# Expert loop of a two-layer block: one TensorE signal a step, stages two, five and eight steps apart, PSUM banks in rotation

### Which function is being tuned?

```python
def _mlp(x, gw, uw, dw):
    return jax.nn.silu(x @ gw.T) * (x @ uw.T) @ dw.T
...
x = hidden_states.reshape(B * S, H)            # 2048 tokens, H = 128, inner width I = 88
rw = _route(x, gate_w, gate_bias)              # weights of the 8 kept experts, 0 elsewhere
expert_out = jax.vmap(lambda gw_, uw_, dw_: _mlp(x, gw_, uw_, dw_))(Wg, Wu, Wd)
routed = jnp.einsum('eth,te->th', expert_out, rw)
shared = _mlp(x, Sg, Su, Sd)
out = (routed + shared).reshape(B, S, H)
```

### What does the change do?

The four signals of a step (`xt_ready`, `gu_ready`, `th_ready`, `d_ready`) become one, `step_done`, given with the last matmul of the step. The order in a step is now DN, q or k, TH, x, GU. TH lies five and DN eight steps behind x, in place of four and six. A step uses three banks, one for DN and TH, one for x, one for GU, and the next step the three after them, of eight (of seven in the last 16 steps, where bank 7 is left to q and k). `hm` and `hmT` have four buffers each. Stores of a group of four blocks are issued right behind the load that follows eight steps later, and the queue's order around the halves and at the end goes with that.

```diff
-    AHEAD = 12
-    GU, TH, DN = 2, 4, 6
+    AHEAD = 16
+    GU, TH, DN = 2, 5, 8
+    RING = 4
...
-        hm = sb("hm", [P, 2, 2, KI])
-        hmT = sb("hmT", [P, 2, 2, P])
+        hm = sb("hm", [P, RING, 2, KI])
+        hmT = sb("hmT", [P, RING, 2, P])
...
-        def beside_pairs(s):
-            return ps[:, 6 + (s + 1) % 2, :]
+        BESIDE = 7
+        def bank_of(s, u, role):
+            if not isinstance(s, int) or s < EARLY:
+                return (3 * u + "axg".index(role)) % 8
+            if s < NPAIR:
+                return (3 * (s - EARLY) + "axg".index(role)) % BESIDE
+            if s < NPAIR + GU:
+                return {(0, "a"): 6, (0, "g"): 0, (1, "a"): 1, (1, "g"): 2}[s - NPAIR, role]
+            return 4 + (s - NPAIR - GU) % 3
+        def pair_of(s, u, role, at, n):
+            return ps[:, bank_of(s, u, role), at:at + 2 * n].rearrange("p (a m) -> p a m", a=2)
...
             def quad_in(r, body, src, at):
-                sp.wait_ge(xt_ready, body * 8 + (2 * r + 2))
+                sp.wait_ge(step_done, body * 8 + (2 * r + 2))
...
                 for r in range(4):
                     quad_in(r, body, src, at + r)
-                    if r >= 2:
-                        quad_out(r - 2, body, dst, store + (r - 2))
-                    else:
-                        quad_out(r + 2, body - 1, dst, store + (r - 2))
+                    quad_out(r, body - 1, dst, store + r)
...
             for r in range(FLYING):
                 sp.wait_ge(s_sc[1][r], 16 * (TILES[1] * TOP_K // FLYING))
-            quads(BODIES[0] - 1, xq[1], 0, oq[0], QUADS[0] - 4)
-            for r in range(4):
-                quad_in(r, BODIES[0], xq[1], 4 + r)
-                if r >= 2:
-                    quad_out(r - 2, BODIES[0], oq[1], r - 2)
-                else:
-                    quad_out(r + 2, BODIES[0] - 1, oq[0], QUADS[0] + (r - 2))
+            quads(BODIES[0] - 1, xq[1], 0, oq[0], QUADS[0] - 8)
+            quads(BODIES[0], xq[1], 4, oq[0], QUADS[0] - 4)
             with sp.Fori(1, BODIES[1] - 1) as j:
                 q = sp.snap(j * 4)
-                quads(j + BODIES[0], xq[1], q + 4, oq[1], q)
-            for r in range(2):
-                quad_out(r + 2, sum(BODIES) - 2, oq[1], QUADS[1] - 6 + r)
+                quads(j + BODIES[0], xq[1], q + 4, oq[1], q - 4)
+            for r in range(4):
+                quad_out(r, sum(BODIES) - 2, oq[1], QUADS[1] - 8 + r)
             for o in range(2):
                 write_parts(sp, 0, o)
-            sp.wait_ge(d_ready, NT + (BLOCKS[0] + untouched * TILES[1]) // 2)
+            sp.wait_ge(step_done, (BLOCKS[0] + untouched * TILES[1]) // 2 + DN)
...
                 static = isinstance(s, int)
+                act.wait_ge(step_done, s + 1)
                 if not static or DN <= s:
...
-                    act.wait_ge(d_ready, s + (NT - DN + 1))
-                    act.activation(ob[:, quad, 2 * part:2 * part + 2], ps[:, 6 + (u - DN) % 2, 0:2 * M].rearrange("p (a m) -> p a m", a=2),
-                                   ACT.Copy).then_inc(acc_done, 1)
+                    act.activation(ob[:, quad, 2 * part:2 * part + 2], pair_of(s, u, "a", 0, M), ACT.Copy).then_inc(acc_done, 1)
...
                 if not static or TH <= s < NPAIR + TH:
-                    act.wait_ge(th_ready, s + (NT - TH + 1))
...
+                    act.activation(hmT[0:KI, (u - TH) % RING], pair_of(s, u, "a", 2 * M, P)[0:KI], ACT.Copy).then_inc(th_copied, 1)
                 if not static or GU <= s < NPAIR + GU:
-                    act.wait_ge(gu_ready, s + (NT - GU + 1))
...
+                    if not static or s >= GU + 2:
+                        act.wait_ge(hm_ready, s + (NT - GU - 1))
+                    act.activation(sg[:, (u - GU) % 2], pair_of(s, u, "g", 0, I2)[:, :, 0:I], ACT.Silu).then_inc(sg_ready, 1)
...
             def dve_pair(s, u):
                 static = isinstance(s, int)
+                if not static or s < NPAIR:
+                    v.wait_ge(step_done, s + 1)
+                    v.tensor_copy(xbT[:, u % 2], pair_of(s, u, "x", 0, P)).then_inc(x_copied, 1)
                 if not static or GU <= s < NPAIR + GU:
                     v.wait_ge(sg_ready, s + (NT - GU + 1))
...
-                if not static or s < NPAIR:
-                    v.wait_ge(xt_ready, s + 1)
-                    v.tensor_copy(xbT[:, u % 2], ps[:, u % 2, 0:2 * P].rearrange("p (a m) -> p a m", a=2)).then_inc(x_copied, 1)
...
-            def pe_pair(s, u, expert, load=None, beside=None, copied=None):
+            def pe_pair(s, u, expert, load=None, beside=None):
                 static = isinstance(s, int)
+                if static and s >= EARLY:
+                    pe.wait_ge(hm_ready, NT + min(s - TH + 1, NPAIR))
                 if not static or DN <= s:
                     pe.wait_ge(th_copied, s + (NT - DN + 1))
-                    pe.wait_ge(acc_done, s - (DN - 1))
-                    if copied is not None:
-                        copied(s - 1)
                     for a in range(2):
-                        ins = pe.matmul(ps[:, 6 + (u - DN) % 2, M * a:M * a + M], hmT[0:KI, (u - DN) % 2, a],
+                        ins = pe.matmul(pair_of(s, u, "a", 0, M)[:, a], hmT[0:KI, (u - DN) % RING, a],
...
-                    ins.then_inc(d_ready, 1)
...
                     for a in range(2):
-                        ins = pe.transpose(ps[0:KI, 4 + (u - TH) % 2, P * a:P * a + P], hm[:, (u - TH) % 2, a], idf[:])
-                    ins.then_inc(th_ready, 1)
-                if not static or GU <= s < NPAIR + GU:
-                    pe.wait_ge(x_copied, s - (GU - 1))
-                    for a in range(2):
-                        ins = pe.matmul(ps[:, 2 + (u - GU) % 2, I2 * a:I2 * a + I2], xbT[:, (u - GU) % 2, a],
...
-                    ins.then_inc(gu_ready, 1)
+                        ins = pe.transpose(pair_of(s, u, "a", 2 * M, P)[0:KI, a], hm[:, (u - TH) % RING, a], idf[:])
                 if load is not None:
                     load()
+                if not static or TH + 2 <= s < NPAIR + GU:
+                    pe.wait_ge(th_copied, s + (NT - TH - 1))
...
                     for a in range(2):
-                        ins = pe.transpose(ps[:, u % 2, P * a:P * a + P], xin[:, quad, 2 * part + a], idf[:])
-                    ins.then_inc(xt_ready, 1)
+                        ins = pe.transpose(pair_of(s, u, "x", 0, P)[:, a], xin[:, quad, 2 * part + a], idf[:])
+                if not static or GU <= s < NPAIR + GU:
+                    pe.wait_ge(x_copied, s - (GU - 1))
+                    for a in range(2):
+                        ins = pe.matmul(pair_of(s, u, "g", 0, I2)[:, a], xbT[:, (u - GU) % 2, a],
...
+                ins.then_inc(step_done, 1)
...
             def beside_last(s):
-                if s == NPAIR + GU:
+                if s == NPAIR + TH - 1:
                     pe.wait_ge(stack_ready, 1)
-                if NPAIR + GU <= s < NPAIR + TH:
-                    for c in range(2):
-                        max_scores(0, 0, 2 * (s - NPAIR - GU) + c)
+                if NPAIR + TH - 1 <= s < NPAIR + TH - 1 + TB:
+                    max_scores(0, 0, s - NPAIR - TH + 1)
```

More of the change, by code:

```diff
@@ L263, in build @@
         rows_back, comb, summed, s_wk = sem("rows_back"), sem("comb"), sem("summed"), sem("s_wk")
-        xt_ready, x_copied, s_sh = sem("xt_ready"), sem("x_copied"), sem("s_sh")
+        step_done, x_copied, s_sh = sem("step_done"), sem("x_copied"), sem("s_sh")
         gu_ready, sg_ready, hm_ready = sem("gu_ready"), sem("sg_ready"), sem("hm_ready")
@@ L374, in _ @@
                 quad_in(r, 0, xq[0], 4 + r)
-                if r >= 2:
-                    quad_out(r - 2, 0, oq[0], r - 2)
             with sp.Fori(1, BODIES[0] - 1) as j:
                 q = sp.snap(j * 4)
-                quads(j, xq[0], q + 4, oq[0], q)
+                quads(j, xq[0], q + 4, oq[0], q - 4)
             for r in range(FLYING):
                 sp.wait_ge(s_sc[1][r], 16 * (TILES[1] * TOP_K // FLYING))
-            quads(BODIES[0] - 1, xq[1], 0, oq[0], QUADS[0] - 4)
-            for r in range(4):
-                quad_in(r, BODIES[0], xq[1], 4 + r)
-                if r >= 2:
-                    quad_out(r - 2, BODIES[0], oq[1], r - 2)
-                else:
-                    quad_out(r + 2, BODIES[0] - 1, oq[0], QUADS[0] + (r - 2))
+            quads(BODIES[0] - 1, xq[1], 0, oq[0], QUADS[0] - 8)
+            quads(BODIES[0], xq[1], 4, oq[0], QUADS[0] - 4)
             with sp.Fori(1, BODIES[1] - 1) as j:
                 q = sp.snap(j * 4)
-                quads(j + BODIES[0], xq[1], q + 4, oq[1], q)
-            for r in range(2):
-                quad_out(r + 2, sum(BODIES) - 2, oq[1], QUADS[1] - 6 + r)
+                quads(j + BODIES[0], xq[1], q + 4, oq[1], q - 4)
+            for r in range(4):
+                quad_out(r, sum(BODIES) - 2, oq[1], QUADS[1] - 8 + r)
             for o in range(2):
                 write_parts(sp, 0, o)
```

(76 more changed lines are left out.)

### What does the profiler show before the change?

How to read it: one execution, slowest core, us unless ns; L and a number is a source line. 1 busy time by engine, 2 the same in 40 slices (tenths; PEclk the granted TensorE clock), 3 DMA queues, 4 the chain that set the end, 5 groups by cost and what they waited for, 6 DMA issues and landing times.

```text
span 719.2 us, 12452 instructions
## 1 busy us (share of the span) xinstructions
PE 559.1 (78%) x3470; PEld 350.1 (49%) x3471; DVE 486.7 (68%) x1122; ACT 378.0 (53%) x842; POOL 396.2 (55%) x419
## 2 busy tenths in 40 slices
PE   4931970006999989999697799879989999879983
PEld 2330750006999989999575133223223323335552
DVE  5499684003656555776476888689887887769865
ACT  4300420002666656665466777756767777867631
POOL 7330567776656544466568788877839000235542
PEclk9975785556999999999899799989999999999998
DMA  5999751115777757777455335214303210000001
GB/s 187 369 397 260 274 171 44 55 51 161 220 216 222 211 160 201 208 203 205 121 167 173 84 106 158 64 30 141 91 22 100 60 36 1 2 1 0 16 15 30
DMA packets 101861, 94.08 MB, mean 131 GB/s; under 512 B 11014, under 2 KB 86886, under 8 KB 101606
## 3 DMA queue, kind: packets, MB, share of 16 engines
q1 hardware_dynamic: 93630, 76.81, 35.3%
q0 software_dynamic: 8192, 16.79, 7.9%
HBM read 45.92 MB, written 47.19 MB: 129 GB/s over the span
## 4 chain that ended last, share of the span: by engine, by line
POOL 39%; PE 20%; issue 17%; DMA 12%; DVE 9%; ACT 1%; POOLq 0%; DVEq 0%; SPq 0%; ACTq 0%
POOL xd L496 14%; POOL big L511 9%; DMA xd<-xt,idx 7%; POOL arena L511 6%; PE ps L1468 4%; PE ps L1458 4%; DMA big<-od,idx 4%; PE ps L1613 3%; PE ps L1448 2%; POOL arena L525 2%; DVE st L798 2%; POOL arena L523 2%; POOL rstd L448 1%; POOL big L525 1%; DVE arena L1195 1%
## 5 line engine op out<-in xcount | busy, mean ns | idle before, releaser
L496 POOL DMA_INDIRECT xd<-xt,idx x128 | 129.2, 1010 | 84.5 <-issue 59.0
L1078 DVE TENSOR_REDUCE mx<-ps 128x2 f32<-128x1024 f32 x128 | 151.0, 1216 | 31.1 <-PE ps L1448 30.7
L706 ACT ACTIVATE big<-ps 128x512 f32<-128x512 f32 x256 | 141.3, 597 | 50.7 <-PE ps L1458 48.2
L511 POOL DMA_INDIRECT big<-od,idx x80 | 78.7, 983 | 60.1 <-issue 24.2
L1354 PE MATMUL ps<-arena,xbT 128*128 x512 | 101.3, 322 | 0.1
L1364 PE MATMUL ps<-idf,big 128*128 128x128 f32 x256 | 50.5, 280 | 62.5 <-DMA big<-xd 62.5
L1000 DVE TENSOR_TENSOR hm<-sg,ps 128x176 f32<-128x176 f32 x128 | 43.0, 336 | 76.3 <-ACT sg L645 67.3
L1458 PE MATMUL ps<-arena 128*128 128x512 bf16 (+1 forms) x256 | 85.9, 388 | 5.5 <-ACT big L706 4.6
L1004 DVE COPY xbT<-ps 128x256 f32<-128x256 f32 x128 | 53.3, 417 | 53.1 <-PE ps L1364 52.9
L645 ACT ACTIVATE sg<-ps 128x176 f32<-128x176 f32 x128 | 40.6, 317 | 90.2 <-PE ps L1354 86.1
L1448 PE MATMUL ps<-arena 125*128 125x512 bf16 (+1 forms) x256 | 71.8, 394 | 16.9 <-DVE mx L1078 14.2
(11 more groups left out here) (215 smaller groups left out, 878.2 us busy)
## 6 DMA issues: line engine op xcount, KB each, us to landing
xd<-zeros SPq DMA_DIRECT2D x2, 8192.0 KB, 44.6
big<-xd SPq DMA_DIRECT2D x64, 256.0 KB
od<-big SPq DMA_DIRECT2D x64, 256.0 KB, 2.3
arena<-scr SPq DMA_DIRECT2D x96, 96.0 KB
arena<-w_gu SPq DMA_DIRECT2D x1, 5632.0 KB
scr<-places SPq DMA_DIRECT2D x8, 384.0 KB, 3.0
arena<-w_d SPq DMA_DIRECT2D x1, 2816.0 KB
xd<-xt,idx POOLq DMA_INDIRECT x128, 2.2
```

Source lines behind the costliest of these rows:

```text
L496: pool.indirect_dma_start(out=xd[f], out_offset=bass.IndirectOffsetOnAxis(ap=idx[:, t, k:k + 1], axis=0), in_=xt[:, t], in_offset=None).th ...
L511: pool.indirect_dma_start(out=slot[:, k], out_offset=None, in_=od[f], in_offset=bass.IndirectOffsetOnAxis(ap=idx[:, t, k:k + 1], axis=0)). ...
L706: act.activation(ering[:, HG * (mt % 2) + h], ps[:, 4 + h % 2, :], ACT.Exp, scale=SCALE).then_inc(exp_ready, 1)
L1078: v.tensor_reduce(mx[:, k, TB * h + 2 * a:TB * h + 2 * a + 2], ps[:, 2 * a:2 * a + 2, :], AX_X, ALU.max).then_inc(s1_free, 1)
```

### How fast was the old version?

| | |
|---|---|
| median of 3 runs | 722.44 us |
| profiled execution, its time and its span | 721.03 us, 719.2 us |
| busy: PE, DVE, ACT, POOL | 559.1, 486.7, 378.0, 396.2 us |
| granted TensorE clock, mean | 0.896 |
| chain that ended last | POOL 39%, PE 20%, issue 17%, DMA 12%, DVE 9% |
| its largest lines | POOL scatter L496 14%, POOL gather L511 9% and 6% |

### What did the forecast say?

The prediction took GpSimd's chain of waits from 70 to 526 us, not the expert loop, to bound the kernel. It summed 722.4 + 4 + 2 - 2 to about 726.5 us, range 718 to 733.

### Faster or slower?

The kernel now needs 2.3% more time.

The changed kernel takes 739.5 us (median of 10 runs, 736.29 to 741.54), beside 722.52 us for the kernel before (10 runs, 718.15 to 726.99): ratio 1.0234, 95% interval 1.0198 to 1.0271, 17 us slower.

What follows compares the result with a forecast made beforehand.

Steps and rivals of the forecast that it cites:

- the first drain: End of the first half: last pair leaves PSUM about 4 us later, so GpSimd's first gather starts near 282 us.
- a bank of its own for q and k: Separate PSUM bank for q and k near the loop's end: a gain of perhaps 2 us.
- the second drain: Loop's end: q and k parts, last stores and second gather pushed back 3 to 6 us, partly the same 4; booked 2.
- the loop's step was no lever: Expert loop: TensorE nearly saturated at 1.50 us a step; fewer signals and looser waits save an estimated 0.05 us a step.
- the delay passes through GpSimd to the end: Attention waits for GpSimd's sums in turn, so the later gathers reach the kernel's end.
- strongest way to a faster kernel: Last 22 us before 378 paced by TensorE's waits on shared banks: looser rotation takes off 8 us, time about 716 us.

### Why was the prediction wrong?

The main cause: the loop now gives its results up later at both of its ends, and engines that set the end of the kernel wait there. The old kernel with only these two delays put in (GpSimd's first gather 6 us later behind the scatter, the first sequence's q and k parts written four steps of the loop later) took 740.58 us, ratio 1.0245 (1.0179 to 1.0310), as against 1.0234 for the change itself. In it, too, VectorE's normalise met GpSimd's sum (its four instructions took 4.83 us in place of 1.10), so the delays alone can bring that meeting about.

The prediction added up 4 us for the first drain (the first half's last pairs leave the pipeline and are stored, and GpSimd gathers), 2 for the second (the end of the loop), and took 2 off for a bank of its own for q and k: 4 us in all, where 17 were measured. What failed is the sum, not the path: the second drain was taken as partly contained in the first and booked at 2, the meeting of VectorE and GpSimd was not in it, the first drain was sized too small, and the gain did not come.

- **That the loop's step was no lever: right.** The prediction gave the step a saving of about 0.05 us, by an estimate. Within a pass of eight steps it stayed at 1.48 us. But at the start of each pass the changed loop stops; here are VectorE's copies of x that follow the first transposes of two successive loop passes (start, us, engine, line, operation), before and after, and the stop on TensorE after:

```profile
192.14 0.42 DVE L1004 COPY xbT<-ps 128x256 f32<-128x256 f32 x1
...
204.16 0.42 DVE L1004 COPY xbT<-ps 128x256 f32<-128x256 f32 x1
```

```profile
202.18 0.42 DVE L1001 COPY xbT<-ps 128x256 f32<-128x256 f32 x1 [1.06 <-PE ps L1362]
...
214.89 0.42 DVE L1001 COPY xbT<-ps 128x256 f32<-128x256 f32 x1 [1.01 <-PE ps L1362]
```

```profile
225.81 0.71 PE L1341 MATMUL ps<-arena,hmT 96*128 x4 [0.56 <-issue]
```

  Eight steps went from 12.0 to 12.7 us. At the start of a pass TensorE's sequencer reads the expert numbers of the blocks that lie behind, and with the last stage eight steps back these are 16 in place of 12 (`load_ids(-4, 4)` for `load_ids(-3, 3)`). That fits a longer stop, but no run tried it by itself; the kernel with one signal and the old depth, which kept the 16, stopped there as well, and its trace puts most of that down to a wait for ScalarE. The stop cost nothing in these executions: in the first half the changed loop, too, stood still until the scatter's last rows were loaded, and in the second it took 100.8 us from the first gather to its last transposes of x, 100.7 before.

- **That the delay passes through GpSimd to the end: right, and about one to one.** In the old kernel a first gather about 9.8 us later cost 10.2 us by the ratio (6.9 to 13.4).

- **The first drain, put at 4 us: measured 6.3** (from the load's issue to the gather, 21.5 us beside 15.3). The prediction counted two more steps and the rest of a third; these took 4.1, as forecast. It left out that in the new order the matmul by gate and up weights comes behind x, so it now also stands behind the late load: 1.17 us at the low clock that TensorE was granted after 4.0 us without work (0.50 from 268 to 272 us, the lower of its two levels; the same four instructions take 0.60 from 275.65 us on, at full clock). With the slower x ahead of it that is 1.4 us. The store's landing took 1.0 us more, the load's 0.2 less.

- **The second drain, put at 3 to 6 us and then booked at 2: the larger mistake of the two.** The prediction took it as partly the same 4 us. It is a wait of its own, behind the first: the queue writes q and k parts behind a store that is now two steps later, and load and scores follow. Counted from the first gather, the write came 6.0 us later than before. Written two stores earlier in the changed kernel, the parts gave back 5.8 us (733.72 us; some 8 by the ratios to the kernel before); written later in the old kernel, they cost 0.59% (0.19 to 0.99; 729.42 us). So the size of 3 to 6 was near, and the booking at 2 was wrong.

- **The 2 us for the bank of its own for q and k: not found.** The prediction took off 2 us, and named 8 as the most to be gained, for TensorE's waits on shared banks near the loop's end. From the first sequence's transposes to the loop's last transposes of x it took 24.2 us (363.35 to 387.55), and 24.6 before (353.89 to 378.44). The prediction's strongest way to a faster kernel rested on the same waits and fell with them.

- **A term that was missing: about 4 us for VectorE meeting GpSimd.** The first scores came 14.1 us later and the second gather 12.2, so attention ran later against GpSimd than before, and a normalise that used to end 0.8 us ahead of GpSimd's sum began 0.2 us ahead of it, and its four instructions took 4.84 us in place of 1.10, with attention's transposes behind them (TensorE waited 3.95 us). A microsecond decides whether they meet: with both drains shortened in the changed kernel the four still took 4.84 us, while in the old kernel with only the parts late they ended 0.15 us ahead of the sum and took 1.10. Holding the sum until the normalise was done gave back 4.2 us (735.31 us); the intervals of the two ratios overlap (1.0123 to 1.0233 beside 1.0198 to 1.0271), but with both drains shortened the same edit gave 5.6 us (731.96 to 726.38). The Trainium skill's page "SBUF — State Buffer", section "SBUF: two separate sides", says that a GpSimd instruction and a VectorE instruction in a mode that uses two ports take a shared pair of ports under an exclusive lock, and that the loser is fully blocked for the whole instruction. The trace agrees in this: each of the four, 0.3 us alone, ended just behind one of GpSimd's four, the last at 434.32 us. In which mode the normalise ran, no run shows.

- With all three taken out of the changed kernel it took 726.38 us (1.0056, 1.0025 to 1.0087). To shorten the first drain, this kernel leaves out the right rows for 16 blocks, so it measures the time and is not one to use. Both drains and the meeting thus hold 13 of the 17 us. What the other 4 are stays open. In the profiled execution the first gather came only 14.0 us behind the end of the scatter (15.3 before), but the scatter itself ended 5.8 us later (268.23 us); whether it does so in every execution, and whether the edit or the loop's slower pass makes it so, no run shows. That the two delays alone made the whole loss in the old kernel does not settle it either: the lower end of that interval, 1.0179, leaves some 4 us.

### What carries over to other kernels?

A deeper pipeline can cost nothing in the middle and still be paid for at each end, once for every place where another engine waits for its last output: count the ends, and follow each of them separately, through the stores and the order of the DMA queue, to the engine that sets the end. Two drains in a row add up; don't book the second as part of the first without a row that shows them overlap. A step bound by its own work gains nothing from fewer signals, and a shift of a few microseconds can bring two engines onto each other that had just missed, so look for near misses in the rows.

### What did the runs show of the hardware?

When VectorE's four normalise instructions met GpSimd's four sums, they were not held until the last sum was over, and neither ran freely: they went through one for each GpSimd instruction. The changed kernel, each instruction by itself (start, us, engine, line, operation):

```profile
429.48 2.18 DVE L810 TENSOR_SCALAR xt<-tmp,mv,rstd 128x128 f32<-128x128 f32 x1
429.66 1.90 POOL L527 TENSOR_TENSOR arena<-arena,wk 128x1024 f32<-128x1024 f32 x1
431.58 1.41 DVE L810 TENSOR_SCALAR xt<-tmp,mv,rstd 128x128 f32<-128x128 f32 x1
431.64 1.26 POOL L529 TENSOR_TENSOR arena<-arena 128x512 f32<-128x512 f32 x1
432.91 0.88 DVE L810 TENSOR_SCALAR xt<-tmp,mv,rstd 128x128 f32<-128x128 f32 x1
432.98 0.73 POOL L529 TENSOR_TENSOR arena<-arena 128x256 f32<-128x256 f32 x1
433.71 0.61 DVE L810 TENSOR_SCALAR xt<-tmp,mv,rstd 128x128 f32<-128x128 f32 x1
433.79 0.46 POOL L529 TENSOR_TENSOR arena<-arena 128x128 f32<-128x128 f32 x1
```

Each of VectorE's began 0.06 to 0.18 us ahead of one of GpSimd's and ended 0.07 to 0.10 us behind it; alone it takes about 0.3 us. GpSimd's took as long as without the meeting (1.90 us beside 1.91 for the first): here VectorE alone paid. The same order stands in the four other profiles in which the two met.
